# A new order of the steps in a block-attention kernel, with exponentials as steps of their own

### What does this kernel compute?

```python
x = x + attn(layernorm(x))     # 8 sequences of 512 tokens, 128 wide, 16 heads of 64
x = x + ffn(layernorm(x))      # top-1 gate, 8 experts of capacity 512, and a residual MLP

# attn: 64 buckets of 8 tokens; 4 local heads look at their bucket and both neighbours
dots = einsum('bnie,bnje->bnij', blq, look_around(blk))
local_out = einsum('bnij,bnje->bnie', softmax(dots), look_around(blv))
# 12 sorting heads look at their bucket and at a mixture of all buckets
R = softmax(relu(einsum('bud,bdv->buv', concat(bq.sum(2), bk.sum(2)), sort_w)))
bk2 = concat(einsum('buv,bvtd->butd', R, bk), bk); bv2 = the same of bv
sink_out = softmax(bq @ bk2 * dh ** -0.5) @ bv2
out = concat(local_out, sink_out) @ w_out + b_out
# ffn: each token goes to a slot of its expert, counted in the order of all tokens
out = res_mlp(a) * coef[:, :1] + moe(dispatch(a)) * coef[:, 1:] + residual
```

### What was edited?

One generated list (`plan(chunks, following)` with its two tables of added steps) gives way to two written ones, TURN_ORDER for the looped turns and LAST_ORDER for the fourth. In them S, E, P, T and V are a unit's scores, exponential, softmax, transposition to keys and values; the other words are kind, chunk and number. ScalarE's exponential was carried out at the place of "softmax" and has a step "exp" now; the sorting matrix "R" is three steps (shift, exp, scale). TensorE waits for several emptied banks with one wait for each engine that empties them; the second half of an output product waits for the unit that it needs; the store of the gating's columns stands ahead of a later group of DMAs.

```diff
-NORM_AFTER = {("softmax", 1): [("ffn norm", "x1")], ("softmax", 3): [("ffn norm", "scale y")],
...
-              ("softmax", 13): [("gating", "slots")], ("softmax", 14): [("dispatch", 0, 4)],
-              ("softmax", 15): [("dispatch", 4, 8)]}
...
+UNIT_STEPS = {"S": "scores", "E": "exp", "P": "softmax", "T": "to keys", "V": "values"}
+TURN_ORDER = """
+    S0 k.1.0 E0 rt.1 k.1.1 P0
+    S1 v.1.0 k.1.2 k.1.3 next_norm.stats v.1.1 v.1.2 E1 v.1.3 P1 T0
+    S2 vr.1.0 vr.1.1 kn.1.0 kn.1.1 kn.1.2 V0 vr.1.2 T1 ffn_norm.x1 E2 kn.1.3 vr.1.3 P2
+    S3 q.1.0 q.1.1 q.1.2 q.1.3 E3 V1 T2 kr.1.0 kr.1.1 kr.1.2 kr.1.3 v.2.0 P3 v.2.1
+    S4 rt.2 k.2.0 T3 ffn_norm.scale_y k.2.1 E4 V2 k.2.2 k.2.3 V3 P4
+    S5 v.2.2 kn.2.0 next_norm.0 v.2.3 out.0.0 E5 P5 T4 vr.2.0 kn.2.1 kn.2.2
+    S6 out.0.1 E6 P6 T5 vr.2.1 kn.2.3
+    S7 ffn_norm.y vr.2.2 q.2.0 q.2.1 q.2.2 V4 ffn_base kr.2.0 kr.2.1 E7 vr.2.3 ffn_norm.of_y q.2.3 kr.2.2 T6 kr.2.3
+        V5 v.3.0 P7 v.3.1
+    S8 k.3.0 V6 k.3.1 E8 k.3.2 ffn_norm.scale_rows T7 v.3.2 k.3.3 ffn_norm.rows rt.3 V7 v.3.3 P8 kn.3.0 at.0
+    S9 kn.3.1 out.1.0 E9 at.1 T8 P9 kn.3.2
+    S10 gates gating.shift T9 vr.3.0 gating.exp E10 next_norm.1 out.1.1 kn.3.3 P10
+    S11 q.3.0 q.3.1 V8 kr.3.0 E11 kr.3.1 q.3.2 next_bias gating.choose V9 vr.3.1 q.3.3 kr.3.2 kr.3.3 vr.3.2 T10 xt.0
+        P11 xt.1
+    S12 vr.3.3 T11 E12 V10 k.0.0 k.0.1 next_x v.0.0 P12
+    S13 V11 E13 out.2.0 v.0.1 prefix T12 v.0.2 P13 gating.locate
+    S14 out.2.1 T13 E14 P14 feats.0
+    S15 q.0.0 feats.1 q.0.1 V12 E15 P15 feats.2 k.0.2 v.0.3 T14 logits.0 V13 logits.1 T15 R.shift V14 R.exp k.0.3
+        q.0.2 V15 gating.slots q.0.3 R.scale dispatch.0.4 dispatch.4.8 out.3.0 out.3.1
+"""
+LAST_ORDER = """
+    ffn_norm.x1 rt.1 v.1.0 v.1.1 v.1.2 v.1.3 vr.1.0 vr.1.1 vr.1.2
+    S0 k.1.0 k.1.1 E0 P0 k.1.2 k.1.3
...
+    S14 T12 V11 out.2.0 E14 P14 T13
+    S15 out.2.1 prefix V12 E15 P15 T14 V13 gating.locate V14 T15 out.3.0 V15 gating.slots dispatch.0.4 out.3.1
+        dispatch.4.8
+"""
...
+def plan(order):
 
     steps = []
...
-            if k:
-                h = len(jobs) // 2
-                steps += jobs[:h] + [("to keys", u - 1)] + jobs[h:h + 1] + [("softmax", u)] + jobs[h + 1:]
-                steps.append(("values", u - 1))
...
+    for word in order.split():
+        if word[0] in UNIT_STEPS:
+            steps.append((UNIT_STEPS[word[0]], int(word[1:])))
         else:
...
-                elif kind == "softmax":
+                elif kind == "exp":
                     u = step[1]
...
+            def all_emptied(jobs):
+
+                for who, done in (("act", work_act), ("dve", work_dve)):
+                    nth = [banks.nth[job][1] for job in jobs if EMPTIED_BY[job[0]] == who]
+                    if nth:
+                        pe.wait_ge(done, banks.value(who, max(nth) + 1))
```

More of the change, by code:

```diff
@@ L92 @@
               "logits": "dve", "kr": "dve", "out": "dve"}
-NEXT_AFTER = {("softmax", 0): [("next norm", "stats")], ("softmax", 8): [("next norm", 0)], ("values", 8): [("next norm", 1)],
-              ("softmax", 10): [("next bias",)]}
-NORM_AFTER = {("softmax", 1): [("ffn norm", "x1")], ("softmax", 3): [("ffn norm", "scale y")],
[L100 to L104, removed]
-              ("softmax", 13): [("gating", "slots")], ("softmax", 14): [("dispatch", 0, 4)],
-              ("softmax", 15): [("dispatch", 4, 8)]}
@@ L109, in plan @@
-def plan(chunks, following):
-    def four(name, c):
-        return [(name, c, n) for n in range(4)]
-    steps = []
[L117 to L128, removed]
-        else:
[L130 to L134, removed]
-            if k:
-                h = len(jobs) // 2
-                steps += jobs[:h] + [("to keys", u - 1)] + jobs[h:h + 1] + [("softmax", u)] + jobs[h + 1:]
-                steps.append(("values", u - 1))
[L139 to L154, removed]
@@ new lines @@
+"""
+LAST_ORDER = """
+    ffn_norm.x1 rt.1 v.1.0 v.1.1 v.1.2 v.1.3 vr.1.0 vr.1.1 vr.1.2
+    S0 k.1.0 k.1.1 E0 P0 k.1.2 k.1.3
+    S1 kn.1.0 vr.1.3 T0 E1 kn.1.1 kn.1.2 kn.1.3 V0 P1
+    S2 T1 E2 P2
+    S3 q.1.0 q.1.1 q.1.2 kr.1.0 kr.1.1 T2 kr.1.2 E3 V1 kr.1.3 q.1.3 v.2.0 V2 P3
+    S4 ffn_norm.scale_y k.2.0 v.2.1 E4 T3 P4
+    S5 k.2.1 V3 k.2.2 k.2.3 v.2.2 out.0.0 E5 rt.2 P5 T4
+    S6 v.2.3 kn.2.0 out.0.1 ffn_norm.y E6 P6 V4 kn.2.1 kn.2.2 T5 kn.2.3
+    S7 vr.2.0 q.2.0 vr.2.1 kr.2.0 T6 q.2.1 E7 ffn_base ffn_norm.of_y q.2.2 V5 kr.2.1 kr.2.2 q.2.3 V6 P7 vr.2.2 kr.2.3
+        vr.2.3 T7 ffn_norm.scale_rows
+    S8 ffn_norm.rows v.3.0 k.3.0 k.3.1 v.3.1 E8 P8 k.3.2 V7 k.3.3
+    S9 rt.3 kn.3.0 out.1.0 E9 P9 at.0 kn.3.1 T8
+    S10 kn.3.2 v.3.2 out.1.1 kn.3.3 E10 T9 P10 v.3.3
+    S11 at.1 kr.3.0 V8 E11 kr.3.1 gates gating.shift q.3.0 gating.exp kr.3.2 vr.3.0 q.3.1 q.3.2 gating.choose kr.3.3
+        q.3.3 T10 vr.3.1 P11
+    S12 vr.3.2 vr.3.3 E12 V9 P12 T11
+    S13 E13 P13 V10
+    S14 T12 V11 out.2.0 E14 P14 T13
+    S15 out.2.1 prefix V12 E15 P15 T14 V13 gating.locate V14 T15 out.3.0 V15 gating.slots dispatch.0.4 out.3.1
+        dispatch.4.8
@@ L157, in first_plan @@
+"""
+def plan(order):
+    steps = []
+    for word in order.split():
+        if word[0] in UNIT_STEPS:
+            steps.append((UNIT_STEPS[word[0]], int(word[1:])))
+        else:
+            steps.append(tuple(int(part) if part.isdigit() else part.replace("_", " ") for part in word.split(".")))
+    return steps
 def first_plan():
@@ L160, in first_plan @@
     return ([("v", 0, n) for n in four] + [("feats", g) for g in range(3)] + [("k", 0, n) for n in four] +
-            [("logits", 0), ("logits", 1), ("R",)] + [("q", 0, n) for n in four])
+            [("logits", 0), ("logits", 1), ("R", "shift"), ("R", "exp"), ("R", "scale")] + [("q", 0, n) for n in four])
 class Banks:
@@ L436, in x_tiles @@
         return cols.rearrange("p (t r) -> p t r", r=ROW)[:, :, 0:D]
-    FIRST, TURN, LAST = first_plan(), plan(range(CHUNKS), True), plan(range(CHUNKS), False)
+    FIRST, TURN, LAST = first_plan(), plan(TURN_ORDER), plan(LAST_ORDER)
     before_first = {"full": 0, "act": 0, "dve": 0}
@@ L533, in turn @@
                                  view(v_nat, 8 * g, 8, 0, [[256, W], [1, 256]])).then_inc(own_loaded, 16)
-                if c == 2:
+                if c == 3:
                     emptied(sp, banks, ("at", 1))
@@ L539, in turn @@
                 for g in range(16):
-                    if c == 3 and g == 1:
+                    if c == 3 and g == 8:
                         sp.wait_ge(at_stored, it * 16 + 16)
@@ L696, in turn @@
                     empty(step, feats_t[:, g * 512:g * 512 + 512], bank(banks, step))
-                elif kind == "R":
+                elif step == ("R", "exp"):
                     emptied(act, banks, ("logits", 1))
@@ L797, in rlink, with shifted_logits @@
                 dve.wait_ge(r_link, it * R_LINKS + (R_LINKS + k + 1))
-            def sort_matrix():
+            def shifted_logits():
                 lw = [bank(banks, ("logits", g))[:, 0:(b - a) * 64].rearrange("p (h v) -> p h v", v=BUCKETS)
@@ L811, in sort_matrix @@
                         view(rstat, 0, P, a, [[1, b - a], [0, BUCKETS]]), ALU.max, ALU.subtract).then_inc(work_dve, 1)
+            def sort_matrix():
                 dve.wait_ge(r_exped, it + 2)
@@ L885, in ffn_norm @@
                 if part == "x1":
+                    dve.wait_ge(work_dve, banks.value("dve", 0))
                     layer_norm_stats(nc, norm_link, x, bn, ln_small, PART, 1e-5, ffn_var, WIDE_LN)
@@ L938, in turn @@
             for step in steps:
-                if step[0] == "R":
+                if step == ("R", "shift"):
+                    shifted_logits()
+                elif step == ("R", "scale"):
                     sort_matrix()
@@ L993, in turn, with free_bank @@
         def turn(it, steps, banks):
-            def free_bank(job):
+            def all_emptied(jobs):
[3 more added lines that the diff above has]
+                        pe.wait_ge(done, banks.value(who, max(nth) + 1))
+            def free_bank(job, *inputs):
                 n = banks.nth[job][0]
                 if n >= WORK_BANKS:
-                    emptied(pe, banks, banks.order[n - WORK_BANKS])
+                    all_emptied(inputs + (banks.order[n - WORK_BANKS],))
                 elif n == 0 and steps is not FIRST:
@@ L1003, in free_bank @@
                     pe.wait_ge(work_dve, banks.value("dve", 0))
+                else:
+                    all_emptied(inputs)
                 return bank(banks, job)
@@ L1011, in scores @@
                 elif u % 4 == 0:
-                    emptied(pe, banks, ("q", c, 3))
-                    emptied(pe, banks, ("kr", c, 3))
-                    emptied(pe, banks, ("k", c, 3))
+                    all_emptied([("q", c, 3), ("kr", c, 3), ("k", c, 3)])
                 if u:
@@ L1059, in values, with xt @@
                 last.then_inc(o_full, 1)
+            def xt(c, n):
+                return [("xt", 1)] if c == 0 and n == 0 and steps is TURN else []
```

(28 more changed lines are left out.)

### What does the profiler show before the change?

One profiled execution on the slowest core, in us unless ns is written; L12 is line 12 of the kernel. 1 busy time (PEld: TensorE's weight loads), 2 busy tenths in 40 slices (PEclk: granted clock), 3 DMA queues, 4 the chain that ended last, 5 costly groups with the idle time before them and its releaser, 6 DMA issues. The chain is left out here.

```text
span 826.5 us, 20200 instructions
## 1 busy us (share of the span) xinstructions
PE 736.9 (89%) x7894; PEld 556.6 (67%) x7894; DVE 493.2 (60%) x1310; ACT 399.5 (48%) x680; POOL 122.8 (15%) x169
## 2 busy tenths in 40 slices
PE   0889999997999999879999998899999769979993
PEld 0566777774667767656768776667777765657663
DVE  6167775664777756738776467486855836521224
ACT  0556564644456555345565553564746214524430
POOL 9500101022010010300100103001000130213451
PEclk9989999999999999999999899999999968999997
DMA  8283314330222132302222324022133113032317
GB/s 226 47 244 65 61 30 98 65 67 25 54 53 52 47 83 52 87 6 53 53 52 65 65 52 115 2 60 57 42 88 63 41 47 128 16 128 74 108 48 216
DMA packets 65591, 60.65 MB, mean 73 GB/s; under 512 B 7862, under 2 KB 59740, under 8 KB 65372
## 3 DMA queue, kind: packets, MB, share of 16 engines
q1 hardware_dynamic: 63196, 54.57, 27.3%
q0 software_dynamic: 2304, 4.81, 1.6%
HBM read 15.82 MB, written 13.25 MB: 35 GB/s over the span
## 5 line engine op out<-in xcount | busy, mean ns | idle before, releaser
L1057 PEld LDWEIGHTS ps_o<-p_t,vals 128*64 128x64 f32 (+1 forms) x2048 | 67.1, 140 | 41.7 <-ACT p_t L746 31.7
L1057 PE MATMUL ps_o<-p_t,vals 128*64 128x64 f32 (+1 forms) x2048 | 74.9, 227 | 12.4 <-ACT p_t L746 6.3
L1038 PEld LDWEIGHTS ps_e<-ident,p_wide 128*128 128x128 f32 (+1 forms) x512 | 58.9, 140 | 34.3 <-DVE p_wide L471 22.3
L1131 PE MATMUL work<-xn_cur,w_qkv 128*128 128x512 f32 x160 | 80.3, 619 | 0.8 <-DVE r_exp L809 0.5
L1038 PE MATMUL ps_e<-ident,p_wide 128*128 128x128 f32 (+1 forms) x512 | 69.1, 279 | 11.4 <-DVE p_wide L471 11.2
L746 ACT COPY p_t<-ps_e 128x1024 f32<-128x1024 f32 (+1 forms) x64 | 64.7, 1011 | 29.8 <-PE ps_e L1038 29.4
L723 ACT COPY q_diag<-work 64x512 f32<-64x512 f32 x128 | 74.2, 580 | 8.4 <-PE work L1131 6.9
L1371 ACT ACTIVATE h_t<-ps_h,cols 128x512 f32<-128x512 f32 x64 | 43.9, 687 | 58.1 <-PE ps_h L1520 58.0
L1180 PE MATMUL work<-w_out,att_t 128*128 128x128 f32 x512 | 63.9, 284 | 6.1 <-ACT att_t L753 6.1
L753 ACT COPY att_t<-ps_o 128x512 f32<-128x512 f32 x64 | 37.7, 589 | 64.5 <-PE ps_o L1057 64.4
L672 ACT COPY v_nat<-work 128x512 f32<-128x512 f32 x64 | 37.4, 586 | 60.4 <-PE work L1123 60.3
(11 more groups left out here) (251 smaller groups left out, 1226.6 us busy)
## 6 DMA issues: line engine op xcount, KB each, us to landing
vals<-v_nat SPq DMA_DIRECT2D x192, 64.0 KB
vals<-v_re SPq DMA_DIRECT2D x192, 64.0 KB
vals<-v_nat SPq DMA_DIRECT2D x48, 80.0 KB
disp<-keys SPq DMA_DIRECT2D x1, 2112.0 KB, 8.9
xe_all<-disp SPq DMA_DIRECT2D x8, 264.0 KB, 4.1
x_sb<-in_x_dram SPq DMA_DIRECT2D x4, 512.0 KB, 7.4
moe<-keys SPq DMA_DIRECT2D x1, 2048.0 KB, 14.8
at<-a_cols SPq DMA_DIRECT2D x4, 512.0 KB, 2.7
```

Source lines behind the costliest of these rows:

```text
L1038: last = nc.tensor.transpose(ps_e[0:n, g * P:g * P + P], p_wide[:, g * n:g * n + n], ident[:, :])
L1057: last = nc.tensor.matmul(ps_o[64 * j:64 * j + 64, g * 64:g * 64 + 64], vals[c % 2][0:n, o:o + 64], p[:, j], start=True, stop=True)
L1131: nc.tensor.matmul(free_bank(step), w_qkv[:, o:o + P], tokens[:, part * 512:part * 512 + 512], start=True, stop=True).then_inc(work_full, 1)
```

### How fast was the old version?

| what | value |
|---|---|
| measured time, median of 3 runs | 828.43 us (826.18 to 832.87) |
| the profiled execution's own time | 828.24 us |
| its span in the trace | 826.5 us |
| TensorE (PE), matmuls | 736.9 us busy, 89% of the span |
| TensorE, weight loads (PEld) | 556.6 us, 67% |
| VectorE (DVE) | 493.2 us, 60% |
| ScalarE (ACT) | 399.5 us, 48% |
| GpSimd (POOL) | 122.8 us, 15% |
| granted TensorE clock, mean | 0.963 |

### What happened to the run time?

Faster: a run takes 4.3% less time than it did.

The changed kernel takes 793.45 us (median of 4 runs, 792.54 to 797.13) where the kernel before takes 828.68; the ratio is 0.957, with a 95% interval of 0.952 to 0.961. That is 35 us faster, against a forecast of 14 and a range that ended at 800.

The account below looks back on a forecast made before the run. The prediction took TensorE to bound the attention turns, so a better order could only remove its waits: 18 us from looped turns plus 7 from the last, less 11 for exposed scatters, 14 us faster, 814 us, range 800 to 830.

Parts of the forecast that it names:

- 18 us for the three looped turns: Looped turns: the new order takes about 6 of the 9.7 us of TensorE's waits in each, 18 us in three.
- its list of a turn: TensorE's waits in one 155 us turn: probabilities 3.7, attention copy 1.8, issue 1.7, values' DMA 1.6, smaller 0.9; 9.7 us.
- The exposed scatters: End of last turn: eight scatters reach some 11 us past TensorE's end and the stage waits for their landing; 11 us lost.
- The last turn's gain: Last turn: 6.4 us of gaps near its end filled with kept output products and values; with the rest, 7 us gained.
- The rival: Order fits engines' real times badly: turn waits stay 9.7 us, last turn gains 2, 837 us; slower by over 1%: 0.12.

### Why was the prediction right in direction and wrong in size?

**The main cause lay outside the written lists.** The prediction added up 18 us for the three looped turns and 7 for the last, less 11 for scatters at the end: a sum for the new order alone. The step that failed is that the small edits beside the lists stood in it at nothing, and so did TensorE's clock. With the old generated lists put back and everything else as changed, the kernel took 805.1 us against 829.9 before: 24.8 of the 35 us. Two small edits carry them. The store of the gating's columns, moved in the DMA queue behind the loads that TensorE needs sooner, gave 12.9 us alone (816.25 against 829.17). Letting the first half of an output product wait for the last but one unit of its chunk, and not for the last, gave 9.3 us alone (819.91). (It is this first half that came free; the second half waits for the same unit as before.) Merging waits gave nothing (830.07 against 829.17). The two sum to 22.2 us of the 24.8, and the rest is within the noise of these runs, whose intervals are some 5 us to either side. The prediction had both waits in its list of a turn, 1.8 us for the attention copy (ScalarE's copy of a unit's result out of PSUM) and 1.6 for the values' DMA, but looked for their removal in the new order, and gave no price to the two edits, which were in the diff. No run has the written orders without the two edits, so whether the orders would have ended these waits by themselves stays open; the edits end them without the orders.

**The orders took about the waits that the forecast gave them, in part by luck.** The prediction listed 9.7 us of TensorE's waits in a looped turn, expected the new order to take about 6 of them, and 7 us more in the last turn: 25 us in all. The windows of the kernel with the old lists and all other edits, cut at the first scores of each turn (us, then TensorE's busy us):

```profile
45.66:204.64 158.98, 150.05 (x1797) 115.43 (x1798) 107.32 (x286) 85.50 (x150) 14.23 (x12) 0.98 0.34 81
204.64:362.88 158.24, 148.79 (x1797) 114.41 (x1798) 107.56 (x286) 85.51 (x150) 12.86 (x12) 0.99 0.26 57
362.88:517.77 154.89, 147.30 (x1797) 113.15 (x1798) 106.85 (x285) 85.49 (x150) 12.78 (x12) 1.00 0.28 61
517.77:659.90 142.13, 132.29 (x1686) 103.96 (x1686) 96.79 (x254) 72.43 (x126) 11.39 (x11) 0.98 0.24 54
```

Without the wait at the stage's end, TensorE's idle time in the four turns was 43.3 us before, 34.8 in this run and 8.1 after the change: the edits took 8.5 us of it, the orders 26.7. In the second turn it was 11.7, 9.5 and 2.1 us, so the orders took 7.3 there; what is left is the loop's own step back. With 12.4 us lost at the end, the orders come to some 14 us in the traces and to 11.7 in the measured times (805.1 to 793.45), where the forecast was 14. Luck has a part in it. The prediction took its waits from 155 us where a turn lasts 160.7, 3.4 of its 9.7 us were the two waits that the edits end, and a looped turn gave more than its 6 us while the last turn gave less than its 7.

**The clock was not in the sum at all.** The waits that the two edits end were worth more than their length: the store alone took 5.7 us of waits off and gave 12.9, the output half 4.7 and 9.3 (the sums are in the table below). In the kernel before, the values step of the third turn that waited 1.46 us was followed by longer pieces (timeline):

```profile
458.44 1.15 PE L1057 MATMUL ps_o<-p_t,vals 128*64 128x64 f32 x32 [1.46 <-DMA vals<-v_nat]
459.52 2.26 PE L1092 MATMUL work<-w_gate,a_cols 128*128 128x10 f32 x16
461.71 1.98 PE L1027 MATMUL ps_s<-keys,q_diag 128*64 128x64 f32 x32
```

The same 16 gating matmuls take 1.95 us and the same 32 score matmuls 1.15 where the clock is full. They did so at this very place when the store was moved (at 453.34 and 455.23 us of that run): the values step had no wait there and the clock stayed at 1.00. The windows around them (the clock is the third number from the end):

```profile
456.00:460.00 4.00, 2.54 (x43) 1.98 (x41) 3.03 (x8) 1.96 (x5) 0.07 (x1) 1.00 0.42 95
460.00:468.00 8.00, 8.00 (x64) 7.38 (x64) 2.56 (x8) 2.11 (x4) 2.28 (x1) 0.57 0.45 92
```

TensorE went from 2.4 to 1.2 GHz for most of 8 us after a wait of 1.5, and some 3.4 us of work were lost (an estimate, 0.43 of 8 us). The Trainium skill, "TensorE: Matmul & The Clock Gate", section "What's actually happening", says that the array's clock has these two rates and follows how busy TensorE has lately been. The trace agrees with that, in that the fall comes behind the wait and the clock is back at 1.00 from 468 us on. Not every such wait is followed by a fall: the same step of the turn before waited 1.59 us and the clock stayed. What decides it was not isolated.

The mean granted clock of the timed executions puts a size on it. The estimate "lost to the clock" below is (1 minus mean clock) times the time; idle time at a low clock is in it too. "Five waits" are the sums of TensorE's waits for widened probabilities, transposed probabilities, the attention copy (by the output product), the values' DMA and masked scores; "end" is its wait before the feed-forward stage. Waits are from one traced execution of each kernel, the clock is the mean of its executions.

| kernel | five waits | end | mean clock | lost to the clock (estimate) | time |
|---|---|---|---|---|---|
| before | 35.1 | 1.0 | 0.967 | 27 | 829.2 to 829.9 |
| before, waits merged | 36.7 | 1.0 | 0.968 | 27 | 830.1 |
| before, output half released earlier | 30.4 | 1.0 | 0.972 | 23 | 819.9 |
| before, store moved | 29.4 | 1.0 | 0.976 | 20 | 816.3 |
| old lists, all other edits | 26.2 | 1.0 | 0.984 | 13 | 805.1 |
| the same, looped turns' last chunk in the new order | 11.9 | 1.0 | 0.977 | 18 | 795.5 |
| the change, exponential at its softmax | 8.2 | 13.4 | 0.974 | 21 | 805.1 |
| the change | 0.7 | 13.5 | 0.977 | 18 | 793.5 |
| the change, last turn's slots computed two units earlier | 0.7 | 1.0 | 0.983 | 13 | 783.4 |

Row by row, the waits and the clock together account for the time: the store saves 5.7 us of waits and about 8 of clock, 13.5 against 12.9 measured; the output half 4.7 and 4, 8.8 against 9.3; all edits with the old lists 8.9 and 14.5, 23.4 against 24.8; the change with the slots early 34.4 and 14, 48.5 against 46.5. In the change as it is, 34.4 and 9 less 12.5 for the end come to 31 against 35; the clock stood at half during most of the idle 13.5 us as well (0.61 in the mean), which costs nothing, and with those 5 us or so the sum is 36. TensorE's other waits hardly changed: they sum to 38.0 us before and 39.8 after. This is a check of sums, and it does not make the clock's part the same for every wait: from the old lists with all other edits to the change with the slots early, 25.5 us of waits went, the mean clock stayed (0.984 and 0.983), and 21.7 us were gained.

**The exposed scatters were right, and a little too cheap.** The prediction expected the eight scatters that send the last turn's rows to the experts to land some 11 us past TensorE's last attention matmul, and the next stage to wait for them. The DMA queue's wait for their landing ended at about 643.5 us (its last loads were issued by 618.85, the wait is 24.6 us long), 10.4 us past TensorE's end at 633.04. The 3 us from there to the next stage's first matmul were not in the sum: the wait at the end of the stage grew from 1.0 to 13.5 us. With the slots computed two units earlier that wait was 1.05 us and the kernel took 783.37 us, 10.1 less than the change. This is also why the written orders seem to bring so little: without that wait they are worth 21.7 us over the old lists (805.1 to 783.4), with it 11.7.

**The last turn's gain was put at 7 us.** On TensorE the turn became shorter by more than that: before, the turn took TensorE from 530.99 to its last product's end at 677.46, 146.5 us; after, from the end of the looped turns' last product at 498.1 to 633.0, 134.9. That is 11.6 us: 6.5 of idle time, of which the orders took 5.1 and the edits 1.4, and 5.0 of busy time, with the fall of the clock at 662 to 676 us among what went.

**The rival**, an order that fits the engines badly, did not happen: in the second turn no wait but the loop's own stayed. The orders' fit does depend on the exponential's own place: with every exponential moved back to its softmax in the same lists, the kernel took 805.08 us, with 7.5 us of waits for probabilities and masked scores.

### What carries over to other kernels?

Before a reordering is judged by its order, price the small edits beside it one by one, each against the wait that it can end: here two such edits, to a store that blocked the loads behind it in one queue and to a product that waited for more than it read, made 25 of 35 us without any new order. On an engine that is busy nine tenths of the time, price a short wait at its length and the clock that may fall behind it. And look for work that an order pushes to the end of a stage where all engines meet; the last consumers of that end, here eight scatters on GpSimd, need their input early even when no engine waits for them.

### What did the runs show of the hardware beyond expectation?

In the kernel before, stretches at half clock stood behind single waits of TensorE (1.46 us at 458 us, 1.38 at 618) and behind two waits a few us apart (1.12 and 1.41 at 345 to 348, 1.80 and 1.89 at 362 to 368). Ahead of the one at 458, TensorE had been busy without a gap from 440 to 456 us. Taking out some 5 us of waits raised the mean granted clock of the executions from 0.967 to 0.976 (store moved) and to 0.972 (output half released earlier), though single executions overlap in the second case (0.967 to 0.975 against 0.961 to 0.972). The relation is not strict: taking out another 14 us of waits with the last chunk's order lowered the mean clock from 0.984 to 0.977, and where 1.46 us of wait in one turn stood before 8 us at a mean clock of 0.57, the same step's 1.59 us in the turn before it changed nothing. The scatters of 128 rows on GpSimd's queue started 1.26 to 1.31 us apart at the end of the changed kernel's attention, 8.9 us from the first to the eighth, and the stage went on 4.5 us after the eighth had been issued.
